# Token units of 140 to 192 in place of 180 in a six-layer local-attention stack on eight cores

### What is the reference?

```python
def local_attention(q, k, v):      # a query sees the 32 keys before it and itself
    ...
    mask = (it < jb) | (it > jb + w) | (jb == -1)
    ...
    attn = jax.nn.softmax(sim, -1)
...
x = L0_attn_x
x = x + _L0_attn_ref(_layernorm(x, axis=-1), L0_attn_W_kqv, L0_attn_m)
y = _layernorm(x, axis=-1)         # written out; the reference has the six layers in _L0_ffn_ref
for i in range(6):
    y = attn_layer(shift_tokens(y), Wqkv[i], q_scale[i], k_scale[i], Wo[i]) + y   # shift_tokens: half of the features
    y = ffn_layer(shift_tokens(y), ln_g[i], ln_b[i], W1[i], b1[i], W2[i], b2[i]) + y   # come from one token earlier
x = x + y
```

### Which lines change?

The two cores of a sequence keep 332 and 180 tokens. A core carries 384 tokens through the first layer (units 192, 192), 352 through the second (160, 192) and 332 through the last four (140, 192): a token that no later layer needs is dropped at the front. The units of all layers end at the same tokens, so the second unit is always the same 192. Sizes that were constants (unit, piece of a unit, keys, half of the heads times a piece) become functions of the unit u; the count of instructions per unit stays as it was. Two more masks by query and some by key cover the padded start in layers 0 and 1, and one column at the start is multiplied by a constant in two places.

```diff
-PER_LAYER, UNIT = 2, 180
-LOCAL = PER_LAYER * UNIT
+PER_LAYER = 2
+UNIT_WIDTHS = [(192, 192), (160, 192)] + [(140, 192)] * (DEPTH - 2)
+LAYER_WIDTHS = [sum(widths) for widths in UNIT_WIDTHS]
+LOCAL, FIRST = LAYER_WIDTHS[0], LAYER_WIDTHS[-1]
+UNIT_MAX = max(max(widths) for widths in UNIT_WIDTHS)
 BEFORE = SEQ - LOCAL
-assert BEFORE + REACH <= LOCAL
-PIECE = UNIT // 2
-KEYS = WINDOW + PIECE
-BLOCKS = -(-PIECE // WINDOW)
+PADDING = SEQ - FIRST
+assert all(LOCAL - width <= l * (WINDOW + 2) for l, width in enumerate(LAYER_WIDTHS))
+assert SEQ - FIRST + REACH <= LOCAL
+assert all(a[0] - b[0] >= sum(a) - sum(b) for a, b in zip(UNIT_WIDTHS, UNIT_WIDTHS[1:]))
+STARTS = [width - FIRST for width in LAYER_WIDTHS]
+PIECE_MAX = UNIT_MAX // 2
+BLOCKS = -(-PIECE_MAX // WINDOW)
 assert BLOCKS * WINDOW + WINDOW == P
+CUT_BLOCKS = [(l, c) for l in range(2) for c in range(BLOCKS)
+              if WINDOW * c - WINDOW < STARTS[l] < WINDOW * (c + 1)]
...
+        def width_of(u):
+            return UNIT_WIDTHS[layer(u)][u % PER_LAYER]
+
+        def piece_of(u):
+            return width_of(u) // 2
+
+        def keys_of(u):
+            return WINDOW + piece_of(u)
+
+        def half_of(u):
+
+            return QUAD * piece_of(u)
...
         def first_token(u):
-            return u % PER_LAYER * UNIT
+            return sum(UNIT_WIDTHS[layer(u)][:u % PER_LAYER])
 
         def block_token(u, b):
-            return first_token(u) + b * PIECE
-
-        def block_width(c):
-
-            return min(WINDOW, PIECE - WINDOW * c)
+            return first_token(u) + b * piece_of(u)
+
+        def table_window(u):
+            at = LOCAL - LAYER_WIDTHS[layer(u)] + first_token(u)
+            return slice(at, at + width_of(u))
+
+        def query_mask(u, b):
+            if block_token(u, b) > 0:
+                return by_query[1]
+            return by_query[2 + layer(u)] if layer(u) < 2 else by_query[0]
+
+        def key_mask(u, b, c):
+            if block_token(u, b) > 0:
+                return by_key[c]
+            if (layer(u), c) in CUT_BLOCKS:
+                return by_key[BLOCKS + 1 + CUT_BLOCKS.index((layer(u), c))]
+            return by_key[BLOCKS if c == 0 else c]
+
+        def block_width(u, c):
+
+            return min(WINDOW, piece_of(u) - WINDOW * c)
...
-                    mm = pe.matmul(QK_BANKS[:, k, j * UNIT:(j + 1) * UNIT], w_qk[l % 2][:, k, pair * P:(pair + 1) * P],
+                    mm = pe.matmul(QK_BANKS[:, k, j * width_of(u):(j + 1) * width_of(u)], w_qk[l % 2][:, k, pair * P:(pair + 1) * P],
...
-                dve.stream_shuffle(swapped[i % 2][:, k, :], QK_BANKS[:, k, 0:HALF_PAIRS], SWAP).then_inc(s_sw, 1)
+                dve.stream_shuffle(swapped[i % 2][:, k, 0:half_of(u)], QK_BANKS[:, k, 0:half_of(u)], SWAP).then_inc(s_sw, 1)
...
-                dve.tensor_tensor(rot[l % 2][:, k, step_pairs(i), x_window(u)], by_pair(k),
-                                  tab_sb[l % 2][:, k, t:t + UNIT].unsqueeze(1).to_broadcast([P, STEP_PAIRS, UNIT]), ALU.mult
+                dve.tensor_tensor(rot[l % 2][:, k, step_pairs(i), x_window(u)], by_pair(u, k),
+                                  tab_sb[l % 2][:, k, table_window(u)].unsqueeze(1).to_broadcast([P, STEP_PAIRS, width_of(u)]), ALU.mult
...
+            def not_if_first(column, edges):
+
+                dve.wait_ge(s_cut, edges)
+                return dve.tensor_scalar(column, column, wide_sb[HALF:P, COLS][:, C_NOT_FIRST:C_NOT_FIRST + 1], None, ALU.mult)
...
-                dve.tensor_tensor(mid_sh[l % 2][0:HALF, w], F_BANK[0:HALF, 0:UNIT], x_sh[l % 2][0:HALF, x_w], ALU.add)
-                dve.tensor_tensor(mid_sh[l % 2][HALF:P, one_later(w)], F_BANK[HALF:P, 0:UNIT],
-                                  x_sh[l % 2][HALF:P, one_later(x_w)], ALU.add).then_inc(f_mid, 1)
+                dve.tensor_tensor(mid_sh[l % 2][0:HALF, w], F_BANK[0:HALF, 0:width_of(u)], x_sh[l % 2][0:HALF, x_w], ALU.add)
+                last = dve.tensor_tensor(mid_sh[l % 2][HALF:P, one_later(w)], F_BANK[HALF:P, 0:width_of(u)],
+                                         x_sh[l % 2][HALF:P, one_later(x_w)], ALU.add)
+                if u == PER_LAYER:
+                    last.then_inc(s_cut, 1)
+                    last = not_if_first(mid_sh[1][HALF:P, STARTS[1]:STARTS[1] + 1], 2)
+                last.then_inc(f_mid, 1)
...
             def residual(u):
-                l, w, x_w = layer(u), mid_window(u), x_window(u)
+
+                l, n = layer(u), width_of(u)
                 if l < DEPTH - 1:
-                    low, high = x_sh[(l + 1) % 2][0:HALF, x_w], x_sh[(l + 1) % 2][HALF:P, one_later(x_w)]
+                    at = first_token(u) - (LAYER_WIDTHS[l] - LAYER_WIDTHS[l + 1])
+                    skip = max(0, -at)
+                    dst, later, to = x_sh[(l + 1) % 2], 1, WINDOW + at
                 else:
-                    at = SKIP + first_token(u)
-                    low, high = last_x[0:HALF, at:at + UNIT], last_x[HALF:P, at:at + UNIT]
+                    skip, dst, later, to = 0, last_x, 0, LOCAL - FIRST + first_token(u)
+                src = slice(first_token(u) + skip, first_token(u) + n)
                 dve.wait_ge(f_w2, u + 1)
-                dve.scalar_tensor_tensor(out=low, in0=F_BANK[0:HALF, 0:UNIT], scalar=vecs[0:HALF, 2, l:l + 1],
-                                         in1=mid_sh[l % 2][0:HALF, w], op0=ALU.add, op1=ALU.add)
-                dve.scalar_tensor_tensor(out=high, in0=F_BANK[HALF:P, 0:UNIT], scalar=vecs[HALF:P, 2, l:l + 1],
-                                         in1=mid_sh[l % 2][HALF:P, one_later(w)], op0=ALU.add, op1=ALU.add).then_inc(f_res, 1)
+                dve.scalar_tensor_tensor(out=dst[0:HALF, to + skip:to + n], in0=F_BANK[0:HALF, skip:n], scalar=vecs[0:HALF, 2, l:l + 1],
+                                         in1=mid_sh[l % 2][0:HALF, src], op0=ALU.add, op1=ALU.add)
+                last = dve.scalar_tensor_tensor(out=dst[HALF:P, to + skip + later:to + n + later], in0=F_BANK[HALF:P, skip:n],
+                                                scalar=vecs[HALF:P, 2, l:l + 1], in1=mid_sh[l % 2][HALF:P, one_later(src)],
+                                                op0=ALU.add, op1=ALU.add)
+                if u == 0:
+                    last.then_inc(s_cut, 1)
+                    last = not_if_first(x_sh[1][HALF:P, WINDOW + STARTS[1]:WINDOW + STARTS[1] + 1], 1)
+                last.then_inc(f_res, 1)
```

More of the change, by code:

```diff
@@ L82 @@
 (EYE16, BY_QUERY, DIAGONAL, BY_KEY, CAUSAL, CAUSAL_T), MASKS = columns(
-    P, 2 * 2 * WINDOW, WINDOW, (BLOCKS + 1) * P, P, P)
-(EYE, MEAN, CENTRE, IN_HEAD, ONES, COLS), WIDE = columns(P, P, P, SLOT, DIM_HEAD, 9)
+    P, 4 * 2 * WINDOW, WINDOW, (BLOCKS + 1 + len(CUT_BLOCKS)) * P, P, P)
+(EYE, MEAN, CENTRE, IN_HEAD, ONES, COLS), WIDE = columns(P, P, P, SLOT, DIM_HEAD, 10)
 (RANK_Q, RANK_K, RANK_ROWS), RANKS = columns(GROUPS * P, GROUPS * P, SEQ)
-LOW_Q, LOW_K, SIGN_Q, SIGN_K, C_EPS, C_TINY, C_SHIFT, C_ZERO, C_LOW = range(9)
+LOW_Q, LOW_K, SIGN_Q, SIGN_K, C_EPS, C_TINY, C_SHIFT, C_ZERO, C_LOW, C_NOT_FIRST = range(10)
 def rotary_constants(first):
@@ L115, in shape_constants @@
     by_query = [np.where(seen & ((part[:, None] >= WINDOW) | (key >= WINDOW)), 0.0, MASKED), np.where(seen, 0.0, MASKED)]
+    for start in STARTS[:2]:
+        token = key - WINDOW + part[:, None] // WINDOW * WINDOW
+        cut = (part[:, None] >= start) & (token < start) & padded
+        by_query.append(np.where(cut, MASKED, by_query[0]))
     diagonal = (np.arange(WINDOW)[None, :] == part[:, None] % WINDOW).astype(np.float32)
@@ L125, in shape_constants @@
         by_key.append(np.concatenate([rows, np.where(seen, 0.0, MASKED)], 0))
+    for l, c in CUT_BLOCKS:
+        key, query = np.arange(P)[None, :] - WINDOW, WINDOW * c + np.arange(WINDOW)[:, None]
+        usual = by_key[BLOCKS if c == 0 else c]
+        cut = (query >= STARTS[l]) & (key < STARTS[l]) & padded
+        by_key.append(np.concatenate([usual[:P - WINDOW], np.where(cut, MASKED, usual[P - WINDOW:])], 0))
     causal = np.where(part[None, :] <= part[:, None], 0.0, MASKED)
@@ L151, in shape_constants @@
                      np.full(P, LN_EPS), np.full(P, 2.0 ** -64), np.full(P, 0.5 * NORM_SHIFT * np.log(2.0)),
-                     np.zeros(P), -1.0 * (part % (SLOT // 2) == 1)], 1)
+                     np.zeros(P), -1.0 * (part % (SLOT // 2) == 1), np.full(P, 0.0 if padded else 1.0)], 1)
     wide = np.concatenate([eye, np.full((P, P), 1.0 / D), eye - 1.0 / D, in_head, np.ones((P, DIM_HEAD)), cols], 1)
@@ L181, in build_program @@
         eye16 = mask_sb[:, EYE16]
-        by_query = [mask_sb[:, BY_QUERY][:, i * 2 * WINDOW:(i + 1) * 2 * WINDOW] for i in range(2)]
-        by_key = [mask_sb[:, BY_KEY][:, c * P:c * P + KEYS] for c in range(BLOCKS + 1)]
+        by_query = [mask_sb[:, BY_QUERY][:, i * 2 * WINDOW:(i + 1) * 2 * WINDOW] for i in range(4)]
+        by_key = [mask_sb[:, BY_KEY][:, c * P:(c + 1) * P] for c in range(BLOCKS + 1 + len(CUT_BLOCKS))]
```

(43 more changed lines are left out.)

114 lines of the change are left out of this document (56 added, 58 removed).

### Where does the old version spend its time?

The page is one execution under the profiler, slowest core; times in us unless marked ns, Lnnn a source line. Parts: engine busy times, 40 slices in busy tenths (PEclk is TensorE's granted clock), DMA queues, the critical chain, the costliest instruction groups (busy, mean ns, idle before and its releaser), DMA issues.

```text
span 489.9 us, 12537 instructions; the slowest of 8 cores (482.4 to 489.9 us)
## 1 busy us (share of the span) xinstructions
PE 467.3 (95%) x4950; PEld 324.9 (66%) x4950; DVE 333.2 (68%) x767; ACT 274.9 (56%) x509; POOL 153.5 (31%) x114
## 2 busy tenths in 40 slices
PE   8999997899999999999999999999999999999875
PEld 3444444477686786876868868677688686786653
DVE  3664636667687786867767868678778686786522
ACT  3343453536846657467476674675746846657440
POOL 4020003516326145072341551714416325143000
PEclk9975799899999999999999999999999999999995
DMA  8474000002000402002220004200040001000000
GB/s 217 35 171 133 0 2 1 0 3 71 18 2 2 119 13 87 3 3 62 70 87 3 2 1 130 87 1 3 3 130 1 1 3 43 3 1 2 1 1 16
DMA packets 22596, 18.75 MB, mean 38 GB/s; under 512 B 10506, under 2 KB 19848, under 8 KB 21772
## 3 DMA queue, kind: packets, MB, share of 16 engines
q1 hardware_dynamic: 22540, 17.97, 13.4%
HBM read 17.77 MB, written 0.20 MB: 37 GB/s over the span
## 4 chain that ended last, share of the span: by engine, by line
PE 91%; DVE 4%; ACT 2%; issue 1%; DMA 1%; POOL 0%; SPq 0%; DVEq 0%
PE ring L806 13%; PE ring L887 10%; PE ring L816 9%; PE bank L898 7%; PE bank L922 6%; PE ring L911 6%; PE ring L834 5%; PE bank L940 5%; PE ring L876 4%; PE bank L826 4%; PE bank L962 3%; PE bank L754 2%; PE ring L860 2%; PE ring L843 2%; PE ring L734 2%; PE ring L684 1%
## 5 line engine op out<-in xcount | busy, mean ns | idle before, releaser
L616 POOL TENSOR_TENSOR arena<-arena 128x720 f32<-128x720 f32 x48 | 88.1, 1845 | 67.3 <-DVE arena L1231 65.4
L609 POOL TENSOR_TENSOR arena<-arena,tab_sb 128x720 f32<-128x720 f32 x24 | 41.2, 1715 | 165.4 <-ACT arena L1040 165.4
L806 PE MATMUL ring<-x_sh,w_qk 128*128 128x180 f32 x384 | 74.6, 331 | 2.6 <-DVE arena L1222 2.5
L1067 ACT ACTIVATE arena<-ring 122x720 f32<-122x720 f32 x48 | 37.0, 771 | 69.5 <-PE ring L887 69.4
L1247 DVE SCALAR_TENSOR_TENSOR arena<-ring,arena 128x360 f32<-128x360 f32 x96 | 49.0, 529 | 30.9 <-PE ring L834 30.9
L806 PEld LDWEIGHTS ring<-x_sh,w_qk 128*128 128x128 f32 x384 | 58.2, 189 | 13.9 <-DVE arena L1222 11.0
L1215 DVE STREAM_SHUFFLE arena<-ring 128x360 f32<-128x360 f32 x96 | 54.1, 563 | 0.1
L887 PE MATMUL ring<-arena 64*122 64x90 f32 x768 | 52.3, 276 | 0.0
L816 PE MATMUL ring<-wv_sb,x_sh 128*122 128x512 f32 x96 | 50.0, 624 | 0.3 <-DVE arena L1222 0.3
L1222 DVE TENSOR_TENSOR arena<-ring,tab_sb 128x360 f32<-128x360 f32 x96 | 49.5, 516 | 0.0
L887 PEld LDWEIGHTS ring<-arena 64*122 64x122 f32 x768 | 44.7, 182 | 6.1 <-issue 4.7
(11 more groups left out here) (112 smaller groups left out, 712.6 us busy)
## 6 DMA issues: line engine op xcount, KB each, us to landing
w_qk<-in_L_ffn_Wqk SPq DMA_DIRECT2D x6, 1024.0 KB, 5.0
wv_sb<-in_L_ffn_Wv SPq DMA_DIRECT2D x6, 512.0 KB, 4.2
wo_sb<-in_L_ffn_Wo SPq DMA_DIRECT2D x6, 512.0 KB, 5.1
w_sb<-in_L_ffn_W SPq DMA_DIRECT2D x6, 341.0 KB, 3.2
w_sb<-in_L_ffn_W SPq DMA_DIRECT2D x6, 128.0 KB
tab_raw<-rotary SPq DMA_DIRECT2D x1, 720.0 KB, 10.9
mask_sb<-masks SPq DMA_DIRECT2D x1, 264.0 KB, 5.3
x_tok<-in_x SPq DMA_DIRECT2D x1, 256.0 KB, 3.4
```

The source lines that it names most:

```text
L616: pool.tensor_tensor(dst, dst, swapped[i % 2].rearrange("p k (a t) -> p k a t", a=STEP_PAIRS), ALU.add).then_inc(s_rot, 1)
L806: mm = pe.matmul(QK_BANKS[:, k, j * UNIT:(j + 1) * UNIT], w_qk[l % 2][:, k, pair * P:(pair + 1) * P], x_sh[l % 2][:, x_window(u)], start=T ...
```

### How long did it take before?

| what | us |
| --- | --- |
| median of 3 runs | 492.38 |
| lowest, highest | 491.90, 494.25 |
| profiled execution: its own time | 491.66 |
| profiled execution: span of its slowest core | 489.9 |
| spans of the eight cores | 482.4 to 489.9 |
| busy in that span: TensorE matmul, VectorE, ScalarE, GpSimd | 467.3, 333.2, 274.9, 153.5 |

### What happened to the run time?

Change in run time: -1.3%.

The changed kernel took 487.6 us (median of 6 runs) against 492.45 us before, 4.9 us less. Two of its six runs (492.32 and 530.33 us) and one of the last experiment (534.87 us) were slow, with cores at a lower granted clock, and the ratios are taken without them. Without them the ratio is 0.9873 [0.9827, 0.9918]: 1.3% or some 6 us faster. The forecast was 487.0 us.

A forecast was written before the change was run, and what follows sets the result against it. TensorE was taken to set the pace in the six layers; 12.8 us saved by fewer tokens, less 7 for unequal pairs and 0.5 for fill and drain, left about 5 us: 487.0 us, range 480.0 to 493.5.

The forecast's parts named there:

- 12.8 us for fewer tokens: Six layers: 2,064 tokens in place of 2,160, 4.4% less, save 12.8 us if TensorE alone sets the pace.
- 7 us lost between unequal units: Five narrow-then-wide pairs, 140 attending while 192 is projected: 1.5 us lost in each, 7 us in all.
- TensorE sets the pace, at the full clock: Six layers: a unit of 180 tokens takes 32.0 us, TensorE busy 31.87, VectorE 24.23, GpSimd 12.31.
- 24 of the 32 us follow the width: TensorE's work per unit in the layers: about 24 of 32 us shrink with the tokens, the rest keeps its size.
- The value projection, the mask and the rounded scores: TensorE work said to keep its size whatever the piece: 4.0, 1.5 and 2.4 us per unit.
- VectorE and GpSimd lose 1.5 us in each narrow-then-wide pair: With 140 attending and 192 projected, TensorE's part shrinks about 1.3 us, VectorE's and GpSimd's grow about 0.5.
- the chain that it had named: Projection of unit s+1 with VectorE close behind: a weight load had waited 0.58 us for VectorE's cosines.
- Another half a us for the longer first fill and last drain: Both ends of the layers: wide first layer lengthens the fill, last unit of 192 the drain, about 0.5 us together.
- The way to the other side: Last four layers: narrow units give nothing back, first layer of 384 costs 3 us: 496 us; slower by over 0.5%: 0.12.
- The 2.5 us per unit: Last four layers, in the slower case: VectorE and the feed-forward chain bind in both kinds of neighbours, 2.5 us per unit.
- its own 0.133 us: Time per token of width in a step of the layers, taken as 24/180 = 0.133 us.

The follow-up runs named there:

- the last experiment: The changed kernel with GpSimd's additions in units of 192 cut to their first 140 tokens from the third layer on: 488.6 us, ratio 0.9917.

### Why the prediction came out near the time

The direction and the sum were right: 5 us less were forecast (487.0 us), and the medians of the runs differ by 4.9 us (487.6 against 492.45; the ratio, 0.9873, makes it about 6). But the two large terms of the sum, 12.8 us for fewer tokens and 7 us lost between unequal units, were both too big, and their errors cancelled. That is luck. With the measured terms the sum is 9.9 - 4.7 - 0.7, about 4.5 us.

**TensorE sets the pace, at the full clock: held.** The granted clock was 1.00 in the steps before and after. TensorE is busy 31.3 of 31.7 and 30.5 of 30.8 us after the change. With all units at 140, 166, 180 and 192 tokens a step (one unit, from residual to residual) took 27.99, 30.80, 32.24 and 33.48 us, nearly a straight line. The 32.0 us that the forecast gave for a unit were the length of the stretch it had read; a step takes 32.24.

**"24 of the 32 us follow the width": the step that failed.** The kernels with equal units have 0.103 to 0.108 us per token, that is 58 to 60% of a step, not 75%. For the 96 tokens fewer this makes 9.9 us and not 12.8. The value projection, the mask and the rounded scores did keep their time, as forecast, though it is 5.9 us a unit and not 7.9. The mistake was to count all others as proportional. From 180 to 140 tokens, 22% less, the output projection fell by 22%, but the scores by key by only 15%. These load the keys as weights, 122 and then 102 of them, since the 32 keys ahead of a piece stay. The sixteen matmuls of one such step take 1.09, 0.94 and 1.14 us for 122, 102 and 128 keys, and sixteen with the same 90 queries but 64 columns of weights take 0.79. The Trainium skill, TensorE: Matmul & The Clock Gate, section Step-by-step: what each phase is for, says that the time of a weight load goes by its columns and not by its rows. The loads agree in kind: 182 and 166 ns for 64 rows of 122 and 102 columns, 187 ns for 64 rows of 128 columns and 190 ns for 128 rows of 128, and 137 ns for 122 rows of 64 columns. Of the other steps that fell by less than the tokens, the attention output (16%) isn't explained by its weights. The spread of the norms and the up projection fell by 12%; one slot of each doesn't follow the width: the last slot of the spread takes 0.43 us at 140 tokens and 0.34 at 192, and the third of the up projection 0.67 and 0.73.

**VectorE and GpSimd lose 1.5 us in each narrow-then-wide pair: right in kind, too large.** (Five times 1.5 is 7.5; the forecast took 7.) One step of 140 and one of 192, in kernels of equal units, add up to 61.47 us; side by side they take 62.50. The loss is 1.03 us a layer: 0.70 with 140 attending and 192 projected, and 0.34 the other way round, which the forecast had left out. Of the 0.70, 0.40 are the chain that it had named: with GpSimd's additions cut to 140 tokens the step fell from 31.72 to 31.32 us. The wait begins at GpSimd, whose busy time in such a step grew from 12.31 to 13.03 us, and on which VectorE's shuffle waits; VectorE's own work over the step didn't grow (24.40 and 24.31 us). What holds the other 0.6 stays open. In the layer of 160 + 192 the two steps took 64.25 us, where the straight line gives 63.6 to 63.7, so the loss there is 0.6. All five layers lose 4.7 us, not 7.

**Another half a us for the longer first fill and last drain: about right, and all of it in the fill.** On cores at the full clock the first unit of 192 comes 2.21 us later to its residual and the last step takes 0.96 us more. Twelve tokens at 0.103 us would be 1.24 us each. So the fill costs 1.0 us more than the count by tokens holds and the drain 0.3 less, 0.7 together. With all units equal the fill grows by 0.17 to 0.20 us per token, nearly twice what a step does. In most cores of the profiled executions this doesn't show at once: seven cores of the kernel before were at the lower clock for some 3 us of the fill, which hides 0.9 of the 2.2 us.

**The main cause of the result** is thus that TensorE has less to stream in the last four layers: eight steps took 249.95 us in place of 257.89. Without the loss between unequal neighbours they would have gained about 12 us (4 x 2.9 to 3.0), with it they gain 7.9, and the wider first and last units give 3.2 back.

**The way to the other side** (the narrow units give nothing back, 496 us) would have needed the unequal layer to take as long as 360 tokens did, 64.48 us. It took 62.50. The 2.5 us per unit that the forecast put on it don't fit that either: 5 us a layer would be more than the 3.7 us that 28 tokens save at its own 0.133 us, and the kernel would come out later than 496 us.

### What carries over to other kernels?

Where units of several widths can be built, one run at a second uniform width gives the real price of a token. A share worked out from which shapes mention the width was too large by a quarter here, since the overlap with the neighbouring keys and some waits for other engines don't shrink. In a pipeline in which unit s works beside unit s+1, an engine off the critical path can have the wide unit's work while the busiest engine has the narrow one's; here that made 0.40 of the 1.03 us that unequal widths cost. Look for the first wait in that chain, which here was for GpSimd and not for VectorE. What happens at one layer can be read to some 0.02 us from the distance of one recurring instruction in the trace, while the time of the slowest of eight cores moved by more than the whole effect. And a stretch is to be compared between cores with the same granted clock in it: at unequal clocks the fill seemed to cost 1.3 us more and not 2.2.

### What did the runs show of the hardware?

At the full clock the steps of the layers repeat from core to core to 0.02 us, with few exceptions (the largest 28.15 us in place of 27.99), but the cores differ ahead of them. Busy times and granted clock (third column from the end) of the kernel before, 40 to 60 us, in the global attention, core 2 and then core 7 of the same execution:

```profile
40.00:60.00 20.00, 20.00 (x147) 8.77 (x145) 11.05 (x14) 8.92 (x14) 0.00 (x0) 0.64 0.09 35
```
```profile
40.00:60.00 20.00, 19.90 (x211) 9.94 (x207) 12.67 (x19) 13.42 (x23) 0.00 (x0) 1.00 0.02 7
```

Core 2 had a mean granted clock of 0.64 there, so most of the stretch at the lower of the two levels (1.2 and 2.4 GHz), while core 7 had the full clock and issued 211 matmuls to core 2's 147. Both had been at 0.76 and 0.83 in the 20 us before, with TensorE busy 18.8 and 18.6 us. Core 2 reached its first residual at 135.92 us and core 7 at 127.70, and both then took 32.24 us a step. Such a core, where there is one, sets the time of the kernel. In the profiled execution of the changed kernel the slowest core lost its time at the other end: core 5 had a clock of 0.66 from 450 to 460 us where core 6 had 1.00, and took 31.39 us for the last step where core 6 took 28.96.

The groups of the changed kernel by shape, GpSimd's and then VectorE's product of the shuffled halves with the sines (busy us, mean ns, idle before):

```profile
L654 POOL TENSOR_TENSOR arena<-arena,tab_sb 128x768 f32<-128x768 f32 x14 | 25.5, 1818 | 88.2 <-ACT arena L1086 88.2
```
```profile
L1276 DVE TENSOR_TENSOR arena<-arena,tab_sb 128x768 f32<-128x768 f32 x14 | 19.3, 1377 | 1.2 <-ACT arena L1086 1.2
```

GpSimd took 1,818 ns for the product of 128x768 elements with the sines, and VectorE 1,377 ns in the mean for the same product. That mean mixes two cases. Two of these products on VectorE's timeline:

```profile
359.16 1.61 DVE L1276 TENSOR_TENSOR arena<-arena,tab_sb 128x768 f32<-128x768 f32 x1 [0.16 <-ACT arena L1086]
```
```profile
375.20 0.95 DVE L1276 TENSOR_TENSOR arena<-arena,tab_sb 128x768 f32<-128x768 f32 x1
```

The first runs while GpSimd works (its product starts at 358.13 and its additions at 360.03 us), the second while GpSimd is idle. All seven products of VectorE that ran beside GpSimd took 1.61 to 2.59 us, and all seven that didn't took 0.95 us. GpSimd's own product took 1.81 to 1.83 us in every case. Against VectorE alone it thus takes 1.92 times as long. The Trainium skill, GPSIMD Engine Reference, section 3.1 Elementwise — side-by-side cycle accounting, gives 1.96 times for an addition of two tensors of 2,048 elements; this case's product of 768 elements agrees, as long as VectorE's time is taken with GpSimd idle.
